# Second layer of a graph network: the logit is added on GpSimd, and a group's product is split in two

**Profiler page.** One profiled execution on the slowest core, in us unless ns is written; L12 is line 12 of the kernel. 1 busy time (PEld: TensorE's weight loads), 2 busy tenths in 40 slices (PEclk: granted clock), 3 DMA queues, 4 the chain that ended last, 5 costly groups with the idle time before them and its releaser, 6 DMA issues. The chain is left out here.

```text
span 18320.6 us, 575214 instructions
## 1 busy us (share of the span) xinstructions
PE 11652.9 (64%) x193059; PEld 9456.2 (52%) x194033; DVE 12004.7 (66%) x25813; ACT 7500.2 (41%) x21241; POOL 7887.9 (43%) x7672
## 2 busy tenths in 40 slices
PE   5666666666660057786776677777785676667668
PEld 4455555554550045574554655665574465456457
DVE  8555555555552246678997866776686677667667
ACT  0111111111112235584445644664483375366347
POOL 0566666666665645502332045225504623632640
PEclk8666666666665568898888866886696687678569
DMA  7333333333335568787998777787697888878878
GB/s 302 101 97 101 100 98 101 98 100 100 97 99 154 149 161 295 271 315 279 339 332 246 280 259 255 255 292 255 221 329 256 303 292 294 300 279 304 300 266 281
DMA packets 1719188, 4103.17 MB, mean 224 GB/s; under 512 B 336706, under 2 KB 625440, under 8 KB 1718294
## 3 DMA queue, kind: packets, MB, share of 16 engines
q1 hardware_dynamic: 1287670, 3065.78, 51.3%
q0 software_dynamic: 431248, 1034.11, 14.8%
q10 hardware_dynamic: 144, 1.60, 0.0%
HBM read 2932.16 MB, written 1702.21 MB: 253 GB/s over the span
## 5 line engine op out<-in xcount | busy, mean ns | idle before, releaser
L1402 POOL DMA_INDIRECT messages<-exp_stage,exp_block_rows x3324 | 3509.4, 1056 | 5472.0 <-DVE exp_stage L1320 2407.2
L845 POOL DMA_INDIRECT records<-rec,row_i x3125 | 3148.3, 1007 | 2380.1 <-DVE rec L746 1523.1
L1260 PE MATMUL exp_rows<-tab,h 128*128 x39888 | 2183.5, 212 | 965.5 <-issue 569.0
L1260 PEld LDWEIGHTS exp_rows<-tab,h 128*128 128x128 bf16 x39888 | 1875.4, 112 | 1464.4 <-issue 1365.9
L1266 PE MATMUL exp_rows<-tab,h 128*128 x13296 | 1751.0, 306 | 1254.7 <-issue 485.2
L1266 PEld LDWEIGHTS exp_rows<-tab,h 128*128 128x128 bf16 x13296 | 1290.4, 131 | 1714.8 <-issue 1675.4
L1382 ACT CAST exp_stage<-exp_rows 128x576 bf16<-128x576 f32 x1662 | 1052.4, 640 | 1737.9 <-PE exp_rows L1266 1424.5
L1310 DVE TENSOR_TENSOR exp_times<-exp_rows,slots 128x384 f32<-128x384 f32 x1662 | 938.8, 565 | 1173.7 <-PE exp_rows L1260 880.0
L1554 PE MATMUL sum_sums<-sum_slots,sum_onehot 128*128 128x48 bf16 (+1 forms) x53184 | 1533.0, 183 | 272.0 <-DVE sum_onehot L1484 209.8
L1554 PEld LDWEIGHTS sum_sums<-sum_slots,sum_onehot 128*128 128x128 bf16 x53184 | 1448.1, 96 | 372.9 <-issue 344.7
L1338 DVE CAST exp_stage<-exp_rows 128x576 bf16<-128x576 f32 x1380 | 1017.4, 753 | 870.4 <-PE exp_rows L1266 789.7
(11 more groups left out here) (316 smaller groups left out, 25468.6 us busy)
## 6 DMA issues: line engine op xcount, KB each, us to landing
sum_slots<-messages SPq DMA_DIRECT2D x1662, 576.0 KB, 5.6
exp_places<-src_places SPq DMA_DIRECT2D x831, 512.0 KB
slots<-src_places SPq DMA_DIRECT2D x831, 512.0 KB
sum_slots<-messages SPq DMA_DIRECT2D x277, 600.0 KB, 5.6
messages<-zeros SPq DMA_DIRECT2D x124, 1149.0 KB
l_places<-dst_places SPq DMA_DIRECT2D x277, 512.0 KB
recc<-records SPq DMA_DIRECT2D x277, 448.0 KB
l_gate<-records SPq DMA_DIRECT2D x277, 448.0 KB
```

Of the source, the lines that this page charges most:

```text
L845: pool.indirect_dma_start(rec_dram, bass.IndirectOffsetOnAxis(ap=row_i[:, g, k:k + 1], axis=0), rec[:, g, k, :], None).then_inc(put[g], 16)
L1260: last = pe.matmul(rows_at(u, a, k), of, flat[:, bass.ds(ws[c * CH + g] * (3 * width) + j * width, width)], start=j == 0, stop=j == 2)
L1402: pool.indirect_dma_start(lines, bass.IndirectOffsetOnAxis(ap=row_d[:, c, g:g + 1], axis=0), stage[:, c, g, :], None, element_offset=0 if ...
```

**Starting point.**

| what | value |
|---|---|
| time, median of 3 runs | 18349.22 us (18327.26 to 18384.17) |
| profiled execution, its own time | 18322.41 us |
| its span | 18320.6 us |
| TensorE busy | 11652.9 us (64%) |
| VectorE busy | 12004.7 us (66%) |
| ScalarE busy | 7500.2 us (41%) |
| GpSimd busy | 7887.9 us (43%) |
| memory traffic over the span | 253 GB/s |
| mean granted TensorE clock | 0.736 |

**Reference program.**

```python
gate = jax.nn.silu(edge_attr @ W1.T + b1) @ W2.T + b2
ei = emb[atom_z[src]]
ej = emb[atom_z[dst]]
adapt_logit = jnp.sum(ei * (ej @ adaptW.T), axis=-1, keepdims=True)
gate = gate + adapt_logit
cw = jnp.where(distances < CUTOFF, 0.5 * (jnp.cos(jnp.pi * distances / CUTOFF) + 1.0), 0.0)
mj = node_mult[dst]
msg = gate * h[dst] * (cw * mj)[:, None]
agg = jax.ops.segment_sum(msg, src, num_segments=N)
tot = jax.ops.segment_sum(mj, src, num_segments=N)
```

**Modification.** In the stage above, the product of a group is made in two: the 32 columns of embeddings for group t, then the 50 columns of features for group t - 1, each into its own two-deep PSUM ring (24 matmuls each, where 24 matmuls of 82 columns were). VectorE makes the logits of group t - 2 and then the messages of group t - 3. The addition of the scaled logit to the gates moves to GpSimd, between the two. `scaled` has two buffers. GpSimd writes back a group's terms singly, four groups behind its additions, where it wrote two groups in a row. Sizes, bytes loaded and stored, and the split into three terms stay the same.

```diff
--- before.py
+++ after.py
@@ -1711,19 +1711,21 @@
             us = scoped(s4, "l1_us", [P, RS, CS, G], F32)
             uxv = scoped(s4, "l1_uxv", [P, 2, BH, G], F32)
             logit = scoped(s4, "l1_logit", [P, B], F32)
-            scaled = scoped(s4, "l1_scaled", [P, B], F32)
+            scaled = scoped(s4, "l1_scaled", [P, 2, B], F32)
             back = scoped(s4, "l1_back", [P, RS, CH, B, 3, MSG], BF16)
             row_s = scoped(s4, "l1_rows", [P, RS, CH], I32)
             NV = 2
-            ps_hv = s4.enter_context(nc.psum_tensor("ps_hv", [P, NV, 2, 512], F32))
+            ps_h1 = s4.enter_context(nc.psum_tensor("ps_h1", [P, NV, 512], F32))
+            ps_ev = s4.enter_context(nc.psum_tensor("ps_ev", [P, NV, 512], F32))
 
             whole = s4.enter_context(nc.psum_tensor("l1_whole", [P, NU, 512], F32))
             ldp, ldg, ldu, put = (sems(f"l1_{n}", RS) for n in ("places", "gates", "types", "put"))
             l_oh, l_mm, l_rows, l_done, l_step = (sem(f"l1_{n}") for n in ("onehot", "products", "rows", "done", "step"))
+            l_ev, l_used, l_scaled, l_gated = (sem(f"l1_{n}") for n in ("embeddings", "used", "scaled", "gated"))
             l_first, l_rest, l_second, l_last, l_third = (
                 sem(f"l1_{n}") for n in ("first", "less_first", "second", "less_second", "third"))
             hv_flat = hv[:, :, :, :].rearrange("p w j f -> p (w j f)")
-            STEPS = 4
+            BEHIND = 4
             with nc.Block() as block:
                 @block.sync
                 def _(sp):
@@ -1797,49 +1799,51 @@
                         dve.tensor_scalar(onehot[:, q, :, :].rearrange("p n e -> p (n e)"), places[:, q, :],
                                           pcol1[:, :], None, ALU.is_equal).then_inc(l_oh, 1)
 
-                    def messages(i, first, t):
+                    by_group = lambda a: a.rearrange("p (a k) f -> p a k f", a=2)
+
+                    def logits(i, first, t):
                         c, h = t // 2, t % 2
                         q, at = c % RS, slice(h * HS, (h + 1) * HS)
-                        step = lambda k: i * (RH * STEPS) + (t * STEPS + k)
-                        hvg = ps_hv[:, t % NV, :, 0:BH * HV].rearrange("p a (k f) -> p a k f", k=BH)
-                        by_group = lambda a: a.rearrange("p (a k) f -> p a k f", a=2)
-                        dve.wait_ge(l_mm, i * RH + (t + 1))
+                        dve.wait_ge(l_ev, i * RH + (t + 1))
                         if h == 0:
                             dve.wait_ge(ldg[q], (i * AGAIN + (c // RS + 1)) * 16)
                             dve.wait_ge(ldu[q], (i * AGAIN + (c // RS + 1)) * 16)
                         if t or not first:
-                            dve.wait_ge(l_done, i * RH + t)
+                            dve.wait_ge(l_step, i * RH + t)
+                        dve.tensor_tensor(uxv[:, :, :, :].rearrange("p a k f -> p (a k f)"), ps_ev[:, t % NV, 0:B * G],
+                                          us[:, q, at, :].rearrange("p k f -> p (k f)"), ALU.mult).then_inc(l_used, 1)
+                        dve.wait_ge(l_used, i * RH + (t + 1))
+                        dve.tensor_reduce(logit[:, :], uxv[:, :, :, :].rearrange("p a k f -> p (a k) f"), AX.X,
+                                          ALU.add).then_inc(l_step, 1)
+                        dve.wait_ge(l_step, i * RH + (t + 1))
+                        dve.tensor_tensor(scaled[:, t % 2, :], logit[:, :], gate[:, q, at, D + CW],
+                                          ALU.mult).then_inc(l_scaled, 1)
+
+                    def messages(i, first, t):
+                        c, h = t // 2, t % 2
+                        q, at = c % RS, slice(h * HS, (h + 1) * HS)
+                        dve.wait_ge(l_mm, i * RH + (t + 1))
                         if t >= NU or not first:
                             dve.wait_ge(l_third, i * RH + (t + 1 - NU))
-                        dve.tensor_tensor(uxv[:, :, :, :], hvg[:, :, :, MSG:HV], by_group(us[:, q, at, :]),
-                                          ALU.mult).then_inc(l_step, 1)
-                        dve.wait_ge(l_step, step(1))
-                        dve.tensor_reduce(logit[:, :], uxv[:, :, :, :].rearrange("p a k f -> p (a k) f"), AX.X,
-                                          ALU.add).then_inc(l_step, 1)
-                        dve.wait_ge(l_step, step(2))
-                        dve.tensor_tensor(scaled[:, :], logit[:, :], gate[:, q, at, D + CW],
-                                          ALU.mult).then_inc(l_step, 1)
-                        dve.wait_ge(l_step, step(3))
-                        dve.tensor_tensor(gate[:, q, at, 0:D], gate[:, q, at, 0:D],
-                                          scaled[:, :].unsqueeze(2).to_broadcast([P, HS, D]),
-                                          ALU.add).then_inc(l_step, 1)
-                        dve.wait_ge(l_step, step(4))
-                        dve.tensor_tensor(by_group(left(t)), by_group(gate[:, q, at, 0:MSG]),
-                                          hvg[:, :, :, 0:MSG], ALU.mult).then_inc(l_done, 1)
+                        dve.wait_ge(l_gated, i * RH + (t + 1))
+                        dve.tensor_tensor(left(t), gate[:, q, at, 0:MSG],
+                                          ps_h1[:, t % NV, 0:B * MSG].rearrange("p (k f) -> p k f", k=B),
+                                          ALU.mult).then_inc(l_done, 1)
 
                     def turn(i, first, many):
                         for c in range(many):
                             onehots(i, first, c)
                             for h in range(2):
                                 t = 2 * c + h
-                                if t >= 2:
-                                    messages(i, first, t - 2)
-                                elif not first:
-                                    messages(i - 1, False, t - 2 + RH)
+                                for d, step in ((2, logits), (3, messages)):
+                                    if t >= d:
+                                        step(i, first, t - d)
+                                    elif not first:
+                                        step(i - 1, False, t - d + RH)
                     turns_and_rest(dve, TURNS, REST, turn)
-                    for d in (2, 1):
+                    for step, d in ((logits, 2), (messages, 3), (logits, 1), (messages, 2), (messages, 1)):
                         turn_of, t = ended(d)
-                        messages(turn_of, False, t)
+                        step(turn_of, False, t)
 
                 @block.tensor
                 def _(pe):
@@ -1854,28 +1858,41 @@
                     def less_second(i, t):
                         less(i, t, 1, l_second, l_last)
 
+                    def products(i, ws, t, to, width, f0, done):
+                        c = t // 2
+                        for k in range(B):
+                            for j in range(3):
+                                last = pe.matmul(
+                                    to[:, t % NV, k * width:(k + 1) * width],
+                                    onehot[:, c % RS, t % 2 * B + k, :],
+                                    hv_flat[:, bass.ds(ws[t] * (3 * HV) + (j * HV + f0), width)],
+                                    start=j == 0, stop=j == 2)
+                        last.then_inc(done, 1)
+
+                    def embeddings(i, first, ws, t):
+                        if t % 2 == 0:
+                            pe.wait_ge(l_oh, i * RC + (t // 2 + 1))
+                        if t >= NV or not first:
+                            lone_wait(pe, l_used, i * RH + (t + 1 - NV))
+                        products(i, ws, t, ps_ev, G, MSG, l_ev)
+
+                    def features(i, first, ws, t):
+                        if t >= NV or not first:
+                            lone_wait(pe, l_done, i * RH + (t + 1 - NV))
+                        products(i, ws, t, ps_h1, MSG, 0, l_mm)
+                        for d, step in ((2, less_first), (3, less_second)):
+                            if t >= d:
+                                step(i, t - d)
+                            elif not first:
+                                step(i - 1, t - d + RH)
+
                     def turn(i, first, many):
                         ws = windows(PE_ENGINE, win_d, i * RG, many * CH)
-                        for c in range(many):
-                            pe.wait_ge(l_oh, i * RC + (c + 1))
-                            for h in range(2):
-                                t = 2 * c + h
-                                if t >= NV or not first:
-                                    lone_wait(pe, l_done, i * RH + (t + 1 - NV))
-                                for a in range(2):
-                                    for k in range(BH):
-                                        for j in range(3):
-                                            last = pe.matmul(
```

(50 more changed lines are left out.)

**After the run.** The edit hardly moved the run time (+0.26%).

The changed kernel takes 18,398.76 us (median; 18,371.34 to 18,460.82), the kernel before 18,352.1 us in the same set of runs. The ratio is 1.0026, with a 95% interval of 1.0017 to 1.0035: 47 us slower. The prediction was 18,319 us, 30 us faster than before. The measured time lies in its range, and in the class that it thought likeliest (within 0.3%), but on the other side of the time before.

The account below looks back on a forecast made before the run. VectorE set the stage's pace; with the addition moved, the DMA engines, then GpSimd in the last 180 us, would limit it. Gains of 13 to 27 us and 24 us were entered as 18,349 - 30 = 18,319 us, range 18,225 to 18,425 us.

Parts of the forecast that it names:

- the class that it thought likeliest: Whole kernel: a time within 0.3% of the kernel before, given a chance of 0.45.
- The step that failed: Changed stage until about 9,600 us: DMA floor of 2.6 us a group lets 0.03 to 0.06 us through, 13 to 27 us.
- the sum: Whole kernel: 18,349 - 30 = 18,319 us, from gains of 13 to 27 us and 24 us in the changed stage.
- the last stretch: Last 180 us of the stage, DMA share 0.71: GpSimd limits at 2.3 us a group, gaining 24 us over about 80 groups.
- What bounds the stage: Changed stage: VectorE sets the pace at 2.66 us a group, with DMA engines close behind at 97 to 98% busy.
- GpSimd's addition: Changed stage: the 0.558 us addition leaves VectorE with 1.97 us of work and takes an estimated 1 us on GpSimd.
- The rival that the prediction named: Changed stage: addition of 1.3 us or more, or TensorE over 3 us a group; kernel 18,455 us; slower by over 0.3%: 0.23.
- The split product: TensorE in the changed stage: 48 small products a group for 24 take about 1.4 us, so TensorE stays off the path.

**Why the prediction was wrong.**

**The main cause.** The change makes each group's messages one group later relative to the one-hots. The load of the gates waits for messages, and the load of the next chunk's places (from which its one-hot is made) stands behind it in SyncE's queue. So the places came late: VectorE waited 243.0 us for them in 1,000 us of the stage, 0.675 us for each of 360 groups, more than the 0.558 us addition taken off it. The kernel got 0.26% slower (ratio 1.0026, 1.0017 to 1.0035). Taking the places' load out from behind that wait, with all else as changed, gave 0.9981 (0.9969 to 0.9993) of the kernel before; making the messages two groups behind again, and the logits one, gave 0.9967 (0.9954 to 0.9979). The late loads thus cost about 0.45% (1.0026 - 0.9981, measured on two chips, each against the kernel before), some 80 us, and without them the change is a gain.

**The step that failed.** The prediction said that the DMA engines are the floor at "0.98 x 2.66 = 2.6 us a group", "so of the 0.56 us some 0.03 to 0.06 us come through", 13 to 27 us in all. It took for granted that the DMA engines would stay as full as they were. It had the bytes of a group and not the moments at which the loads may start: the messages' move from two to three groups behind has no term in the sum. What came in its place was 0.12 us a group lost (2.78 for 2.66 us) over about 445 groups, 53 us. The DMA share fell to 0.94, and 0.94 x 2.78 = 2.6 us: each group cost the DMA engines the same as before, and they stood idle in between. With the 12 us gained in the last stretch (below) that makes 41 us; the stage was measured 39.9 us longer.

**What bounds the stage: right in the main, the floor a little too high.** The prediction said that VectorE sets the pace at 2.66 us a group and the DMA engines stand close behind. Both kernels with the loads in time did run up against busy DMA engines: from 8,600 to 9,400 us the share was 0.97 in both. But in that stretch they took 2.56 and 2.59 us a group (312 and 309 in 800 us) and moved 349 and 345 GB/s where the kernel before moved 338 GB/s at the same share. So a group can cost the DMA engines 0.97 x 2.56 = 2.5 us, and 2.6 us was no hard floor. Why the same share moved more bytes stays open; it isn't the chip alone, since with only the lag added to the kernel before, on that same chip, a share of 0.94 moved 322 GB/s, as in the changed kernel.

**The sum.** Its terms, 13 to 27 us and 24 us, make 37 to 51 us, and the prediction took off 30 us without saying why. Also, 1,484 us for 554 groups is 2.68 us a group; the 2.66 us is right for the 1,471.1 us from the first to the last embedding product. Neither slip turns the sign.

**The last stretch: right in kind, half in size.** It was to gain 0.3 us a group over 80 groups, 24 us. Counting VectorE's operations from 9,700 to 9,880 us (377 at 5.5 a group before, 327 at 4.5 after) gives 2.63 and 2.48 us: 0.15 us a group, 12 us.

**GpSimd's addition: right in its length, but not free for VectorE.** Estimated at 1 us, it measured 0.834 us, and GpSimd's work for a group (0.834 + 1.058 us) stays under the group's time. The Trainium skill (GPSIMD Engine Reference, section 3.1, Elementwise — side-by-side cycle accounting) gives about 2.6 cycles an element for an addition of two inputs; at the 1.2 GHz that the page has for GpSimd this is an estimate of 0.83 us for 384 elements, and the trace agrees with its 0.834 us. The rival that the prediction named, an addition of 1.3 us or more, didn't come about. With the addition back on VectorE and all else as changed, the kernel took 1.0054 (1.0038 to 1.007) of the kernel before, so that GpSimd's part is a gain (the put-backs were freed of the additions in the same run). But the prediction took the whole 0.56 us off VectorE and left it 1.97 us of work. In the kernels with the loads in time VectorE was busy 852.7 / 393 = 2.17 and 863.0 / 389 = 2.22 us a group, since the one-hots grew from 0.747 to about 1.4 us beside the addition (see the last section).

**The split product: mis-sized.** 48 products were to take about 1.4 us, from 0.029 us for one of 48 columns. They took 434.6 / 10,462 = 0.042 us (50 columns) and 395.8 / 10,416 = 0.038 us (32 columns), 1.91 us a group; with the subtractions, which partly overlap them, TensorE is busy 807.1 / 360 = 2.24 us of 2.78. It isn't the main cause: both kernels with timely loads have the same 48 products and are faster than before. But it isn't off the path either: in them VectorE waited 112.3 (messages two groups behind) and 85.8 us (places loaded ahead) in 1,000 us for the embeddings' product.

**Slower, but not by the rival named.** The prediction's way to a slower kernel was a slow addition or TensorE at its lower clock, 2.85 us a group. The granted clock did fall, from 0.87 to 0.82 of full speed between 8,600 and 9,600 us, but in the two kernels with the loads in time it is 0.87 and 0.89 again. With the places' load moved ahead nothing else was changed, so the lower clock came with the late loads and was not what made them late.

**Not settled.** The kernel before with its messages merely made three groups behind took 1.0036 (1.002 to 1.0053), but only about half of its added idle time lies before the one-hots; the other half is a longer gap ahead of the embedding product. How put-backs issued singly compare with pairs was not tried by itself.

**What to carry to other kernels.**

When a step is moved a stage later in a software pipeline, look up who waits for it: each load whose buffer it frees starts a stage later, and so does every load behind that one in the same queue. Count from the timeline how much earlier than its use a load is issued and how long it takes to land: here places issued 8.5 us or more ahead were never waited for, and in the changed kernel, at 5.7 to 7.7 us, they nearly always were. An engine with a share near 1.0 keeps that share only as long as its work comes in time. A load that is free to start is worth issuing ahead of one that must wait: here that order alone turned 0.26% lost into 0.19% gained.

**What the runs showed of the hardware.**

A one-hot (128x2048 bfloat16, on VectorE) that meets GpSimd's addition is held up for about the addition's whole length. In the changed kernel with the messages two groups behind again it took 1.434 us in the mean instead of 0.747 us. Of the 180 one-hots in the middle of that stage, the 149 that an addition overlapped almost whole took 0.77 us more than 0.747 us. With the places loaded ahead, 115 such one-hots took 0.93 us more, up to 1.41 us, which the addition alone doesn't explain, and the 65 that met none took 0.01 us more. Timeline with the messages two groups behind, VectorE and GpSimd:

```profile
9204.82 1.58 DVE L1799 TENSOR_SCALAR l_onehot<-l_places,pcol 128x2048 bf16<-128x2048 bf16 x1
9204.99 0.85 POOL L1916 TENSOR_TENSOR l_gate<-l_gate,l_scaled 128x384 f32<-128x384 f32 x1
```

1.58 us is nearly 0.75 + 0.85 us. That gives back (1.434 - 0.747) / 2 = 0.34 us a group of the 0.56 us that moved. VectorE's float32 operations with an input in PSUM kept their times beside it (0.579 us for the messages, with the addition on GpSimd or without). In the changed kernel the wait for places kept the two mostly apart: 0.855 us in the mean, (0.855 - 0.747) / 2 = 0.05 us a group, against 0.675 us of waiting. The Trainium skill (SBUF — State Buffer, section SBUF: two separate sides) says that VectorE and GpSimd share a pair of ports, which the operation that starts first holds for its whole length while the other is blocked. The 1.58 us agree with such a block. The order does not: the one-hot's record starts 0.17 us before the addition's, and yet it is the one-hot that grew, while the addition kept its 0.85 us.
